# Token-choice experts: scatter-adds straight into the output with three under way, and another order in the attention stage

**Profiler page.** One profiled execution on the slowest core, in us unless ns is written; L12 is line 12 of the kernel. 1 busy time (PEld: TensorE's weight loads), 2 busy tenths in 40 slices (PEclk: granted clock), 3 DMA queues, 4 the chain that ended last, 5 costly groups with the idle time before them and its releaser, 6 DMA issues. The chain is left out here.

```text
span 1035.1 us, 18462 instructions
## 1 busy us (share of the span) xinstructions
PE 798.8 (77%) x5612; PEld 709.3 (69%) x5612; DVE 647.7 (63%) x1818; ACT 383.7 (37%) x949; POOL 441.9 (43%) x433
## 2 busy tenths in 40 slices
PE   2789999999999976242999999467899964799910
PEld 2778887888878875121999999356677742699910
DVE  3478787888778864486676555135899867355500
ACT  3333333333333320030665546136544320466610
POOL 1012324333343232574843332323588868145652
PEclk9889999999999986555999999779899986799965
DMA  5200644666440000333244431291022213456545
GB/s 177 81 27 2 158 136 120 171 182 159 126 114 9 11 18 18 105 136 106 95 110 113 110 101 25 39 229 36 18 56 56 50 39 72 111 104 105 79 47 119
DMA packets 81075, 92.36 MB, mean 89 GB/s; under 512 B 12731, under 2 KB 75437, under 8 KB 80937
## 3 DMA queue, kind: packets, MB, share of 16 engines
q1 hardware_dynamic: 62953, 75.63, 26.5%
q0 software_dynamic: 18048, 15.81, 10.1%
HBM read 47.48 MB, written 46.27 MB: 91 GB/s over the span
## 5 line engine op out<-in xcount | busy, mean ns | idle before, releaser
L2246 POOL DMA_INDIRECT sum_rows<-r_h,r_x x44 | 67.9, 1543 | 75.0 <-ACT r_h L2161 34.3
L661 POOL TENSOR_SCALAR ve<-mv 111x2 f32<-111x2 f32 x33 | 7.2, 218 | 156.1 <-DVE mv L710 154.9
L2183 POOL DMA_INDIRECT sent_rows<-r_x,r_slot x44 | 62.8, 1427 | 16.8 <-issue 16.8
L1107 POOL DMA_INDIRECT acc_rows<-ow,to_scatter x24 | 38.8, 1616 | 63.5 <-DVE ow L1474 58.6
L674 POOL TENSOR_TENSOR shared<-shared,sinv 111x444 f32<-111x444 f32 x33 | 30.8, 948 | 68.8 <-DVE sinv L757 68.8
L1304 ACT ACTIVATE h_whole<-c_h,bT 128x296 f32<-128x296 f32 x64 | 32.5, 508 | 65.4 <-PE c_h L2511 65.3
L404 PE MATMUL a_o<-PT,Vbd 74*128 74x296 f32 x132 | 50.0, 462 | 8.1 <-DVE OT_low L767 7.0
L578 ACT ACTIVATE PT<-a_pt 74x296 f32<-74x296 f32 x66 | 27.1, 411 | 72.1 <-PE a_pt L397 72.1
L765 DVE CAST OT_high<-a_o 128x296 fp32r<-128x296 f32 x66 | 30.5, 462 | 34.7 <-PE a_o L404 34.7
L1087 POOL DMA_INDIRECT yg<-y_rows,to_gather x24 | 26.2, 1091 | 45.1 <-DVE to_gather L1448 27.4
L2475 DVE TENSOR_TENSOR r_xT_low<-r_bank,r_xT_high 128x256 fp32r<-128x256 f32 x44 | 18.7, 424 | 41.3 <-ACT r_xT_high L2142 41.1
(11 more groups left out here) (379 smaller groups left out, 2677.7 us busy)
## 6 DMA issues: line engine op xcount, KB each, us to landing
sent_rows<-blank SPq DMA_DIRECT2D x12, 1855.0 KB, 13.3
fc_rows<-in_L_ffn_fc1s_dram SPq DMA_DIRECT2D x8, 1024.0 KB, 5.5
fc_rows<-in_L_ffn_fc2s_dram SPq DMA_DIRECT2D x8, 1024.0 KB, 7.7
x_in<-in_x_dram SPq DMA_DIRECT2D x10, 648.0 KB
r_x<-sent_rows SPq DMA_DIRECT2D x44, 132.5 KB, 2.2
out_dram<-sum_rows SPq DMA_DIRECT2D x1, 2368.0 KB, 10.2
y_rows<-shared SPq DMA_DIRECT2D x11, 198.0 KB, 2.1
acc_rows<-shared SPq DMA_DIRECT2D x11, 192.0 KB, 2.1
```

The costliest lines, as they stand in the source:

```text
L1107: nc.gpsimd.indirect_dma_start(out=acc_rows[:, :], out_offset=bass.IndirectOffsetOnAxis(ap=to_scatter[par][0:n, j:j + 1], axis=0), in_=ow[ ...
L2183: nc.gpsimd.indirect_dma_start(out=sent_rows[:, :], out_offset=bass.IndirectOffsetOnAxis(ap=slot[0:rows, k, j:j + 1], axis=0), in_=x3[0:ro ...
L2246: nc.gpsimd.indirect_dma_start(out=sum_rows[:, :], out_offset=bass.IndirectOffsetOnAxis(ap=xg[n % NIN][:, D:D + 1].bitcast(I32), axis=0), ...
```

**Starting point.**

- median of three runs: 1039.02 us
- profiled execution, its own time: 1036.65 us
- its span: 1035.1 us, granted TensorE clock 0.88
- busy: PE, DVE, POOL, ACT: 798.8, 647.7, 441.9, 383.7 us
- chain that ended last: DMA sum_rows<-r_h,r_x: 10% of the span
- indirect DMA into sum_rows, x44: 67.9 us busy, 1543 ns each
- indirect DMA into sent_rows, x44: 62.8 us busy, 1427 ns each

**Reference program.**

```python
def _L1_ffn_ref(x, W_gate_router, expert_bias, Wg, Wu, Wd, Wg_s, Wu_s, Wd_s):   # x: 2368 x 256
    scores = sigmoid(x @ W_gate_router)                       # 8 experts
    _, sel = top_k(scores + expert_bias, 2)                   # two experts for each token
    w = take(scores, sel); w = w / (w.sum(-1) + 1e-20)
    shared = (silu(x @ Wg_s) * (x @ Wu_s)) @ Wd_s
    h = silu(einsum('nd,edf->enf', x[tok], Wg)) * einsum('nd,edf->enf', x[tok], Wu)
    routed = einsum('enf,efd->end', h, Wd)[exp, :] * w        # the row of its own expert
    return shared.at[tok].add(routed)                         # the caller adds the residual h
# the stages ahead of it, each with layer normalisation and residual:
# h = tokens(x); h += attention(ln(h)); h += expert_choice(ln(h)); h += retention(ln(h)); h += _L1_ffn_ref(ln(h))
```

**Change tried.** The scatter-adds go to the output itself, and so do the stores of the sum ahead of them; `sum_rows`, its padding rows and the copy at the end are gone. Blank rows have numbers past the output's last row, and the DMA's bounds check skips them. Three scatters may be under way, each with a semaphore of its own (`lane`). A table made on VectorE holds, for each tile, what the two scatters before it must have reached; GpSimd loads two counts for a tile where it loaded one. A send has 112 rows where it had 111 (the 112th, and tokens past 2368, get a slot out of bounds). In the first stage TensorE does the front's transposes before the tail's; the tail's normalisation moves from VectorE (L715) to ScalarE with a shift from VectorE; GpSimd makes the tail's `rstd` after two of the scalings; other pieces of VectorE and ScalarE move within the step.

```diff
 # last stage, sync
             for g in range(NG):
                 sp.wait_ge(h4_made, g + 1)
+                t1 = min(2 * g + 2, WHOLE)
                 for p0, p1 in R_SPLIT:
-                    sp.dma_start(sum_t[p0:p1, 2 * g:2 * g + 2, :], h[p0:p1, 2 * g:2 * g + 2, :]).then_inc(h4_kept, 16)
+                    sp.dma_start(out_t[p0:p1, 2 * g:t1, :], h[p0:p1, 2 * g:t1, :]).then_inc(h4_kept, 16)
+            sp.dma_start(out_rows[WHOLE * R:TOK, :], h[0:LAST, WHOLE, :]).then_inc(h4_kept, 16)
...
-            landed(sp, NTILE - 2)
-            landed(sp, NTILE - 1)
-            flat = lambda rows: rows.rearrange("(a r) d -> a (r d)", a=64)
-            sp.dma_start(flat(out.rearrange("b s d -> (b s) d")), flat(sum_rows[0:TOK, :])).then_inc(out_done, 16)
-            sp.wait_ge(out_done, 16)
+            for n in range(NTILE - NFLY, NTILE):
+                landed(sp, n)
 # gpsimd: sends
-                    out_offset=bass.IndirectOffsetOnAxis(ap=slot[0:rows, k, j:j + 1], axis=0),
-                    in_=x3[0:rows, j, :], in_offset=None).then_inc(sent, 16)
+                    out_offset=bass.IndirectOffsetOnAxis(ap=slot_whole[0:EVEN, k, j:j + 1], axis=0),
+                    in_=x3_whole[0:EVEN, j, :], in_offset=None, bounds_check=SENT - 1, oob_is_err=False).then_inc(signal, 16)
 # gpsimd: scatters (NFLY = 3)
             def scatter(n, par):
-                if n > 2:
-                    before = pool.value_load(hold[0:1, n:n + 1], min_val=16, max_val=16 * (NTILE // 2))
-                    pool.wait_ge(scattered[1 - par], before)
-                elif n > 0:
-                    landed(pool, n - 1)
-                if n >= 2:
-                    landed(pool, n - 2)
+                held = {back: pool.value_load(hold[0:1, back - 1, n:n + 1], min_val=16,
+                                              max_val=16 * (NTILE // NFLY + 2))
+                        for back in range(1, min(n + 1, NFLY))}
+                for back, count in held.items():
+                    pool.wait_ge(lane[(n - back) % NFLY], count)
+                if n >= NFLY:
+                    landed(pool, n - NFLY)
                 wait_alone(pool, const, x_here[n % NIN], 16 * (n // NIN + 1))
                 wait_alone(pool, const, ow_made, n + 1)
                 nc.gpsimd.indirect_dma_start(
-                    out=sum_rows[:, :],
+                    out=out_rows[:, :],
                     out_offset=bass.IndirectOffsetOnAxis(ap=xg[n % NIN][:, D:D + 1].bitcast(I32), axis=0),
-                    in_=ow[n % NOW][:, :], in_offset=None, compute_op=ALU.add).then_inc(scattered[par], 16)
+                    in_=ow[n % NOW][:, :], in_offset=None, bounds_check=TOK - 1, oob_is_err=False,
+                    compute_op=ALU.add).then_inc(lane[n % NFLY], 16)
 # first stage, scalar: the tail's normalisation, from VectorE
+                    act.wait_ge(ln1_shift, t + 1)
+                    for tile in range(2):
+                        nc.scalar.activation(xn1[:, tile, :], h1[fp][:, tile, :], ACT.Identity,
+                                             bias=shift1[:, tile:tile + 1],
+                                             scale=rstd1[:, tile:tile + 1]).then_inc(xn1_made, 1)
 # first stage, tensor: new order of one step
 # pt(0) pt(1) v(0) pt(2) v(1) | front transposes | tail transposes | pt(3) v(2) | tail logits
 # before: pt(0) | tail transposes | pt(1) v(0) | tail logits | pt(2) v(1) | front transposes | pt(3) v(2)
```

More of the change, by code:

```diff
@@ L41 @@
 SENT_TILES = NE * REGION // P + 16
-N_FILLS = 2 * N_PARTS + 2
+N_FILLS = 2 * N_PARTS
 XW = D + 1 + NE
@@ L57, in program @@
         sent_rows = nc.dram_tensor("sent_rows", (SENT_TILES * P, XW), F32, kind="Internal").ap()
-        sum_rows = nc.dram_tensor("sum_rows", (NT * R + 2 * P, D), F32, kind="Internal").ap()
         scores = ctx.enter_context(nc.sbuf_tensor("scores", [P, NT, NE], F32))
@@ L63, in program @@
             embed_and_attend(nc, stage, const, route, x, tok_W, tok_b, cls_token, pos_embed, Wq, bq, Wk, bk, Wv, bv,
-                             Wo, bo, gate_w, ln_w, ln_b, acc_rows, y_rows, sent_rows, sum_rows, scores)
+                             Wo, bo, gate_w, ln_w, ln_b, acc_rows, y_rows, sent_rows, scores)
         end_stage(nc, const)
@@ L72, in program @@
         experts = ExpertWeights(nc, ctx, eWg, eWu, eWd)
-        retain_and_choose(nc, ctx, const, ready, route, experts, acc_rows, sent_rows, sum_rows, out)
+        retain_and_choose(nc, ctx, const, ready, route, experts, acc_rows, sent_rows, out)
 class Const:
@@ L102, in embed_and_attend @@
 def embed_and_attend(nc, ctx, const, route, x, tok_W, tok_b, cls_token, pos_embed, Wq, bq, Wk, bk, Wv, bv,
-                     Wo, bo, gate_w, ln_w, ln_b, acc_rows, y_rows, sent_rows, sum_rows, scores):
+                     Wo, bo, gate_w, ln_w, ln_b, acc_rows, y_rows, sent_rows, scores):
     sb = lambda n, s, d=F32: ctx.enter_context(nc.sbuf_tensor(n, s, d))
@@ L183, in embed_and_attend @@
     rstd1 = sb("rstd1", [R, 2])
+    shift1 = sb("shift1", [R, 2])
     xn1 = view("activations", R, 2, D)
@@ L226, in embed_and_attend @@
     wo_done, h1_made = sem("wo_done"), sem("h1_made")
-    ln1_stat, ln1_var, ln1_eps, ln1_rstd, xn1_made = (
-        sem(n) for n in ("ln1_stat", "ln1_var", "ln1_eps", "ln1_rstd", "xn1_made"))
+    ln1_stat, ln1_var, ln1_eps, ln1_rstd, ln1_shift, xn1_made = (
+        sem(n) for n in ("ln1_stat", "ln1_var", "ln1_eps", "ln1_rstd", "ln1_shift", "xn1_made"))
     res_made, res_stored = sem("res_made"), sem("res_stored")
@@ L329, in _ @@
             sp.wait_ge(blank_made, 2)
-            for u in range(2):
-                sp.dma_start(sum_rows[NT * R + u * P:NT * R + (u + 1) * P, :],
-                             blank[:, u, 0:D]).then_inc(route.filled, 16)
             with sp.Fori(1, NG // 2 - 1) as i:
@@ L436, in step @@
                     prob_transposes(0)
+                    prob_transposes(1)
+                    values_of(0)
+                    prob_transposes(2)
+                    values_of(1)
+                if front:
+                    pe.wait_ge(emb_out, f + 1)
+                    pe.wait_ge(xn_made, 2 * (f + 1))
+                    for tile in range(2):
+                        for k in range(2):
+                            mm = nc.tensor.transpose(ring[0][:, k * GT + tile * R:k * GT + (tile + 1) * R],
+                                                     xn[:, tile, k * P:(k + 1) * P], const.ident[0:R, 0:R])
+                    mm.then_inc(xnT_done, 1)
                 if tail:
@@ L447, in step @@
                 if attend:
-                    prob_transposes(1)
-                    values_of(0)
+                    prob_transposes(3)
+                    values_of(2)
                 if tail:
@@ L457, in step @@
                     mm.then_inc(lg_done, 1)
[L458 to L471, removed]
                 if front:
@@ L586, in step @@
                     pt_copy(0)
+                    pt_copy(1)
+                if tail:
+                    act.wait_ge(ln1_shift, t + 1)
+                    act.wait_ge(xn1T_done, t)
+                    act.wait_ge(res_made, t)
+                    for tile in range(2):
+                        nc.scalar.activation(xn1[:, tile, :], h1[fp][:, tile, :], ACT.Identity,
+                                             bias=shift1[:, tile:tile + 1],
+                                             scale=rstd1[:, tile:tile + 1]).then_inc(xn1_made, 1)
+                if attend:
+                    pt_copy(2)
+                if front:
+                    act.wait_ge(xnT_done, f + 1)
+                    act.wait_ge(q_done, 4 * f)
+                    nc.scalar.activation(xnT[0][:, :, :].rearrange("p k t -> p (k t)"), ring[0][:, 0:2 * GT],
+                                         ACT.Copy).then_inc(xnT_out, 1)
                 if tail:
@@ L591, in step @@
                 if attend:
-                    pt_copy(1)
-                    pt_copy(2)
+                    pt_copy(3)
                 if tail:
@@ L596, in step @@
                     nc.scalar.activation(lexp[:, :, :], lexp[:, :, :], ACT.Exp).then_inc(lg_exp, 1)
[L597 to L603, removed]
                 if front:
@@ L666, in step @@
                 f, fp, t = g + 1, 1 - par, g - 1
-                if tail:
-                    rstd_of(mv1, ve1, rstd1, ln1_var, ln1_eps, ln1_rstd, t)
                 def scale(j):
@@ L678, in step @@
                     scale(1)
+                if tail:
+                    pool.wait_ge(xn1_made, 2 * t)
+                    rstd_of(mv1, ve1, rstd1, ln1_var, ln1_eps, ln1_rstd, t)
                 if front:
@@ L779, in step @@
                 if attend:
-                    for j in range(3):
-                        shift(j)
+                    shift(0)
+                    shift(1)
+                    inverse(0)
+                    shift(2)
+                    inverse(1)
                 if tail:
@@ L784, in step @@
```

(93 more changed lines are left out.)

**After the run.** Change in run time: -3.2%.

The changed kernel takes 1007.42 us (median of four runs, 999.64 to 1009.52) against 1039.21 us of the kernel before (1038.54 to 1043.17): a ratio of 0.9676, with a 95% interval from 0.9625 to 0.9727. Its profiled execution took 1005.65 us, with a span of 1003.6 us. The prediction was 1005 us.

The account below looks back on a forecast made before the run. Scatters were taken to bound the kernel's end and TensorE the first stage; 1039.0 less 12.5 (copy), 12 (third scatter), 5 (blank tiles) and 5 (first stage) gave 1004.5, predicted as 1005 us, range 988 to 1021.

Parts of the forecast that it names:

- The scatters: End of the last stage: GpSimd's scatters, not TensorE, set the pace, at 2.32 us a tile before the change.
- the third one under way: Last stage: three scatters under way cost GpSimd about 2.0 us a tile against 2.32, about 12 us over some 37 tiles.
- skipped padding rows: Slow end of the last stage, 998 to 1022 us: blank tiles write nothing any more, put at 5 us.
- The floor: Last stage: TensorE's own end, about 987 us, lets no more than some 35 us of scatters and copy be won.
- The copy: Kernel end: removing the copy saves about 10.7 us from its start, and some 2 us around it; 12.5 in the sum.
- The sends: GpSimd's sends of rows: claimed to change little, with no term in the sum.
- The first stage: Bound by TensorE: earlier front rows and less VectorE work gain 5 us over eleven groups, a loss as easily thinkable.

**Why the prediction was right in its sum and wrong in two of its terms.**

**What happened.** The kernel went from 1039.2 to 1007.4 us because the end of its last stage got shorter in three places, read from the two profiles: the scatters take 108.6 us from first to last where they took 124.0 us (-15.4), the stretch up to the first tile takes 203.3 us where it took 214.0 us, nearly all of it because a send has 112 rows where it had 111 (-10.7), and without the copy from `sum_rows` the kernel ends 7.2 us after the start of its last scatter, not 14.5 us (-7.3). The reordered first stage gave nothing in these profiles (+1.7 us up to the load of `h`): it won 1.1 us a group and some 5 us behind the groups, and lost it all to a lower TensorE clock.

**The scatters: right.** The prediction saw that scatters, not TensorE, set the end, and put 12 us on the third one under way and 5 us on skipped padding rows, 17 us in all; 15.4 us came. The third alone is worth 9.8 us of the stretch: with two under way and all else changed the scatters took 118.4 us (8.4 us, 118.6 against 110.2, where 13 needless TensorE transposes a group held the clock of the first stage at full). In the time it is 8.9 us (1000.5 against 991.6 us, both with that clock held). It works as foreseen: about 2.05 us a tile on GpSimd, 1.55 us of it the scatter's own, and half a microsecond ahead of it, where every second scatter waited 1.0 to 1.2 us for a landing before. Each change of expert still drains all scatters, and after TensorE's end six are left. The other 5.6 us (124.0 - 118.4) came with the skipped padding, the new target and the new waits together; no run separates them, so the 5 us put on the padding are neither confirmed nor refuted. The floor that the prediction set, TensorE's end at 987 us and no more than 35 us to win behind it, does not hold: 48 us lay between it and the end of the span, and TensorE's end came 9 us sooner once the tiles were loaded sooner.

**The copy: right in kind, too large.** 12.5 us were predicted: 10.7 us from the copy's start to the end, and some 2 us around it. By that, 2.0 of the 14.5 us from the start of the last scatter to the end were to stay, but 7.2 us did, so 7.3 us came. The reason is GpSimd's DRAIN, the instruction at the end of its program: it starts at 996.2 us and takes 7.2 us. The last landing is seen at 999.2 us, and the kernel then waits 4.4 us more for GpSimd. In the kernel before the same instruction took 6.4 us and was over 8.4 us ahead of the copy's landing, so the copy hid it.

**The sends: missed.** The prediction said only that they change little. A send of 111 rows keeps GpSimd for 1.36 us and is 176 packets; a send of 112 rows takes 0.95 us and is 48 packets, and lands after 2.6 us (median) where it took 4.7 us. There are 44 of them, and in the kernel before the last 14 follow each other on GpSimd with 0.3 us between them, and the first tile is loaded only when the last has landed. With the sends alone put back to 111 rows, bounds check kept and the first stage's clock held, the kernel took 1000.0 us against 991.6 us, and the stretch up to the first tile 213.3 us against 203.1 us. The step that failed was to read the diff's rounding of 111 to 112 as a detail; the page of before had priced the sends (62.8 us on GpSimd), but no row of before showed what one row more would do. The Trainium skill, DMA: Bandwidth & Descriptors, in the section on why a DMA increments its semaphore by 16, says that a DMA is spread over the largest number of engines up to 16 that divides the slowest dimension of both its sides, with an exception for some direct copies from GpSimd; as an estimate from it, that is 16 for 112 rows and 3 for 111. The packet sizes of this case agree: 111 rows go as 27 packets of four rows and 3 of one, which is three equal shares of 37 rows, and 112 rows as 16 shares of seven (one of them short of the row out of bounds). The trace does not name the engines.

**The first stage: wrong.** 5 us were predicted for rows that are ready sooner and for work taken from VectorE, and nothing shows in the time. The order itself is faster than predicted: 31.5 us a group with the clock at full, against 32.6 us, and 298.6 us against 303.7 us from the last group to the load of `h`. But it puts TensorE's waits, for the copies of the probabilities and of the values, next to each other, and in such a stretch (busy 0.50 to 0.79 of each of four microseconds, no single gap over 0.83 us) the granted clock fell from 2.4 to 1.2 GHz in six of nine groups, for about 7 us in the worst. These groups take 33.0 to 34.6 us. With 13 needless transposes put into the gaps the clock stayed at full, each group took 31.5 to 31.9 us, and the kernel took 991.6 us, 15.8 us less. With the old first stage and the rest changed it took 1007.1 us, the same as with the new one. So the step that failed is to price the new order by its waits alone: with the clock held it brings the load of `h` 13.6 us forward (655.9 against 669.5 us), and the fallen clock takes that back. How much of it is not the same in every execution: three groups of the changed kernel's profile kept the clock at full and took 31.5 to 31.6 us, and in two other runs with the same first stage `h` was loaded at 664.2 and 664.6 us, not at 672.0. The Trainium skill, TensorE: Matmul & The Clock Gate, Part 1, says that the array's clock is gated by how busy the engine has been of late; the trace agrees, since 13 transposes a group whose results nobody uses kept it at 2.4 GHz.

So the sum was right partly by luck: the sends' 10.7 us were not in it, and about as much was in it that did not come (6.7 us of the first stage, with its loss, 5.2 us of the copy, 1.6 us of the scatters).

**What stays open.** The changed kernel spreads over some 10 us from run to run, and still over 7 us with the old first stage, but over 1.5 us with the gaps filled. The mean granted clock of the changed kernel's four runs goes with their time (0.888 at 999.64 us, 0.880 at 1005.65, 0.866 at 1009.20 and 1009.52), which fits a clock that falls more often in some executions than in others; with the old first stage it does not (0.889 at 1008.58 us, 0.887 at 1002.65), and what varies there is not known. Nor is the pause of about 4.7 us of GpSimd in the sends of 111 rows, which is part of their cost, explained.

**What to carry to other kernels.**

Where scatters that must keep an order set the end, count how many are under way against the time of one landing, which the timeline prices before anything is changed; what it is worth to let rows that carry nothing fall out of bounds was not measured alone. Where a copy at the end is to go, look at what it hides: here 4.4 us of GpSimd's last instruction came to light behind the last landing. Where GpSimd sends rows by indirect DMA, look at the row count: 112 rows were cheaper than 111. Where TensorE bounds a stage, look after a reordering at the granted clock by group, and not only at the waits: waits that were short and apart can cost more once they stand together. When one part of a change makes the time vary, hold that part steady before the others are measured by the time; until then read them from the stretches of the trace.

**What the runs showed of the hardware that was not expected.**

- An indirect DMA of 112 rows of 1060 bytes costs GpSimd 0.95 us and 48 packets; one of 111 rows 1.36 us and 176 packets.
- A bounds check on an indirect DMA that adds costs GpSimd nothing measurable (1.549 us against 1.539 us, medians of 44).
- GpSimd's DRAIN at the end of the program took 6.1 to 7.7 us in the eight profiles, and without a copy behind it the kernel waited for it.
- TensorE's clock fell to 1.2 GHz behind gaps of which none was longer than 0.83 us, and 13 more transposes a group made the kernel 15.8 us faster.
